# The copy of a step's accumulation bank, moved from VectorE to ScalarE

**Profile.** How to read it: one execution, slowest core, us unless ns; L and a number is a source line. 1 busy time by engine, 2 the same in 40 slices (tenths; PEclk the granted TensorE clock), 3 DMA queues, 4 the chain that set the end, 5 groups by cost and what they waited for, 6 DMA issues and landing times. The chain is left out here.

```text
span 1523.1 us, 27358 instructions
## 1 busy us (share of the span) xinstructions
PE 1283.7 (84%) x10047; PEld 565.1 (37%) x10048; DVE 721.9 (47%) x1892; ACT 1173.7 (77%) x1391; POOL 228.1 (15%) x253
## 2 busy tenths in 40 slices
PE   4159989998988998889889888989888458999897
PEld 2123323332323322333233223232222347888564
DVE  4255574237264255373762443322211477666366
ACT  2159979999988998999799989999999021888310
POOL 3000020002011011000200010000000001555475
PEclk9579999999999999999999989999999665999999
DMA  4453234224414203141352143330300090555444
GB/s 143 129 139 100 84 91 104 56 56 107 101 33 121 64 7 98 37 137 51 100 136 50 28 104 84 70 75 24 70 2 1 33 344 27 161 157 156 106 146 137
DMA packets 79858, 139.78 MB, mean 92 GB/s; under 512 B 24752, under 2 KB 48832, under 8 KB 77568
## 3 DMA queue, kind: packets, MB, share of 16 engines
q1 hardware_dynamic: 61072, 98.17, 23.2%
q0 software_dynamic: 13984, 39.02, 9.3%
q10 hardware_dynamic: 4688, 1.06, 0.3%
HBM read 98.34 MB, written 39.85 MB: 91 GB/s over the span
## 5 line engine op out<-in xcount | busy, mean ns | idle before, releaser
L666 ACT ACTIVATE a_probs<-psum 128x1024 f32<-128x1024 f32 x1088 | 1021.0, 1047 | 69.7 <-PE psum L941 58.6
L966 PE MATMUL psum<-a_probs,V 128*32 128x512 f32 (+3 forms) x5120 | 592.3, 549 | 21.0 <-DVE a_outT L713 8.7
L941 PE MATMUL psum<-q_rows,k_rows 32*128 32x512 f32 (+3 forms) x2560 | 280.2, 452 | 89.3 <-ACT a_probs L666 62.7
L707 DVE TENSOR_TENSOR a_probs<-a_probs,a_cap 128x256 f32<-128x256 f32 x512 | 198.2, 428 | 329.3 <-ACT a_probs L666 325.5
L941 PEld LDWEIGHTS psum<-q_rows,k_rows 32*128 32x128 f32 x2560 | 117.2, 185 | 373.8 <-ACT a_probs L666 278.5
L966 PEld LDWEIGHTS psum<-a_probs,V 128*32 128x32 f32 x5120 | 113.0, 109 | 179.8 <-issue 128.4
L607 POOL TENSOR_TENSOR W<-W 128x640 f32<-128x640 f32 x12 | 25.0, 2107 | 618.4 <-DVE W L806 618.4
L1392 ACT COPY work<-W 128x770 f32 x80 | 66.7, 834 | 60.1 <-DVEq L1421 40.8
L1382 POOL DMA_INDIRECT work<-xn_rows,token x80 | 75.7, 946 | 123.1 <-POOLq L1089 69.6
L1476 PE MATMUL psum<-e_xsT,work 128*128 128x128 f32 x640 | 89.1, 283 | 0.3
L1476 PEld LDWEIGHTS psum<-e_xsT,work 128*128 128x128 f32 x640 | 79.2, 195 | 5.1 <-issue 3.2
(11 more groups left out here) (179 smaller groups left out, 1108.6 us busy)
## 6 DMA issues: line engine op xcount, KB each, us to landing
q_rows<-q_parts SPq DMA_DIRECT2D x256, 64.0 KB, 2.7
k_rows<-k_parts SPq DMA_DIRECT2D x64, 256.0 KB, 5.2
q_parts<-p_outq POOLq DMA_DIRECT2D x48, 256.0 KB, 4.1
k_rows<-k_parts SPq DMA_DIRECT2D x64, 192.0 KB, 3.7
sorted_y<-work SPq DMA_DIRECT2D x80, 128.0 KB
k_rows<-k_parts SPq DMA_DIRECT2D x64, 128.0 KB, 2.5
W<-experts SPq DMA_DIRECT2D x1, 6930.0 KB, 25.5
X<-x SPq DMA_DIRECT2D x8, 512.0 KB, 11.0
```

The lines of the kernel that those rows point to most:

```text
L666: nc.scalar.activation(probs[:, u % P_BUFS], psum[:, s * 2:s * 2 + 2, :], ACT.Exp, scale=SCALE).then_inc(exp_rdy, 1)
L707: done = nc.vector.tensor_tensor(square, square, cap[:, None, :].to_broadcast([P, 2, P]), ALU.min)
L941: done = nc.tensor.matmul(out[:, at_:at_ + BLK - lo], k_rows[TILE_ROWS[head], i * P:(i + 1) * P], q_rows[TILE_ROWS[head], lo:BLK], start=( ...
L966: done = nc.tensor.matmul(psum[head * VC:(head + 1) * VC, ACC, lo:BLK], V4[:, b * QT + i, k, V_AT[h]:V_AT[h] + VC], probs[:, u % P_BUFS, h ...
```

**Timings so far.**

| | before |
|---|---|
| median of 3 runs | 1519.45 us (1519.27 to 1520.15) |
| profiled execution: time, span | 1524.88 us, 1523.1 us |
| TensorE matmul busy | 1283.7 us (84%) |
| ScalarE busy | 1173.7 us (77%) |
| VectorE busy | 721.9 us (47%) |
| GpSimd busy | 228.1 us (15%) |
| exponentials (L666) | 1088, first at 88.7 us, last at 1179.4 us |
| copies of the bank (L713) | 32, first at 104.3 us, last at 1182.6 us |

**Reference program.**

```python
q = _apply_rotary(_rms_norm(q), cos, sin) * q_gain[None, :, None, None]
k = _apply_rotary(_rms_norm(k), cos, sin)
q1, q2 = q[..., :half], q[..., half:]          # half = 8; k and v likewise
a1 = _causal_attn(q1, k1, v1, scale, mask)     # softmax(q k^T * scale, causal) v
a2 = _causal_attn(q2, k2, v2, scale, mask)
y = concatenate([a1 - lp * a2, a1 + lp * a2], axis=-1)
x = x + y.transpose(0, 2, 1, 3).reshape(bsz, seqlen, dim) @ Wo.T
...
x = x + _L0_ffn_ref(_layernorm(x), ...)
```

**Change tried.** ScalarE copies the bank, and VectorE no longer does. The copy stands in ScalarE's program ahead of the two exponentials of the unit that follows the step's last unit by three (`LAG` is 2), behind a wait that those exponentials had already; the last step's copy stands behind all of them.

```diff
@@ -647,6 +647,10 @@
+            def copy_out(n):
+                act.wait_ge(av_done, last[n] + 1)
+                nc.scalar.copy(outT[:], psum[:, ACC, :]).then_inc(ot_rdy, 1)
+
             def all_units(bounded):
                 for t, (n, pieces) in enumerate(units):
@@ -659,12 +663,16 @@
                     if t > LAG:
                         act.wait_ge(av_done, t - LAG)
+                    if t - LAG - 1 in last:
+                        copy_out(last.index(t - LAG - 1))
                     for g in range(PAIRS):
                         u = t * PAIRS + g
                         s = u % S_BUFS
                         act.wait_ge(s_rdy, u + 1)
                         nc.scalar.activation(probs[:, u % P_BUFS], psum[:, s * 2:s * 2 + 2, :],
                                              ACT.Exp, scale=SCALE).then_inc(exp_rdy, 1)
+                act.wait_ge(av_done, UNITS)
+                copy_out(len(STEPS) - 1)
 
@@ -707,10 +715,6 @@
-            def copy_out(n):
-                dve.wait_ge(av_done, last[n] + 1)
-                nc.vector.tensor_copy(outT[:], psum[:, ACC, :]).then_inc(ot_rdy, 1)
@@ -881,8 +885,6 @@
-                    if t - LAG in last:
-                        copy_out(last.index(t - LAG))
```

**Forecast.** The prediction took ScalarE's exponentials to set the pace: 15 us for 32 copies, plus 3 us for late hand-offs, minus 2 us for copies in idle gaps, so plus 16 us, 1535.5 us, range 1529 to 1545.

**Effect.** The edit cost 0.71% of the run time.

The change makes the kernel slower: 1530.59 us median of 4 (1529.75 to 1532.0) against 1519.8 us (1519.27 to 1521.0), ratio 1.0071, 95% interval 1.0053 to 1.0088, or plus 10.8 us by the medians. Timed again in more rounds it was 1532.62 us against 1518.97 us, ratio 1.0083 (1.0063 to 1.0102).

A forecast was written before the change was run, and what follows sets the result against it.

The forecast's parts named there:

- Direction and bound: Attention stretch, about 89 to 1181 us: ScalarE's exponentials set the pace, VectorE has room; slower given 0.91.
- The price of a copy: In ScalarE's stream: 0.589 us for the same shape elsewhere, about 0.48 us of pace after overlap, 15 us for 32.
- No table load beside the copies: In ScalarE's stream: the exponential's table seems to serve copies too, so no table load was expected.
- VectorE's relief: At step ends: 32 copies of 0.69 us leave VectorE, a gain claimed to be off the path.
- The late hand-off: At step ends: TensorE's next product begins about 0.9 us later, mostly hidden by scores banks; 0.1 us a step, 3 us.
- The rival of 1548 us: At step ends: each late product starves ScalarE by its whole 0.9 us, giving near 1548 us; no separate chance given.
- The sum, plus 16 us: Whole kernel: copies 15 us, late hand-offs 3 us, idle gaps minus 2 us, giving plus 16 us.
- the give-back in ScalarE's gaps: Ahead of the exponentials: some copies fall into ScalarE's 69.7 us of idle time, minus 2 us.

**Why the prediction was right.**

The forecast was plus 16 us, 1535.5 us with a range of 1529 to 1545; the measured 1530.59 us lies near its lower end.

The main cause: ScalarE's exponentials set the pace of the attention stretch, and each of the 31 copies between them holds that stream for 0.46 to 0.47 us, 14.4 us in sum. Instructions of the same shape put in the same places, on which no other engine waits, cost 15.0 us with VectorE's copy and the hand-off to TensorE left as they were (they read SBUF and hold the stream for 0.51 us each); twice as many cost 30.2 us. The change was measured at plus 10.8 us (ratio 1.0071, 1.0053 to 1.0088), and at a ratio of 1.0083 (1.0063 to 1.0102) when timed again.

- Direction and bound, that ScalarE's stream is full and TensorE and VectorE have room: right. Most steps in which the exponentials run with hardly a gap became 0.42 to 0.62 us longer, whether they have 5 units or 29.
- The price of a copy, 0.48 us from a neighbour of the same shape (589 ns) less the overlap at its ends: right, 0.465 us. The copies took 624 ns each, and the time from a copy's start to the next exponential is 0.47 us. The Trainium skill, in "ScalarE: Activation LUTs", section "What ACT_TABLE_LOAD costs", says that back-to-back activations overlap by about 93 ns; the trace shows more: the quickest exponentials, of 1.02 us, follow the last one after 0.90 to 0.91 us (447 of 1087 before), an overlap of about 0.12.
- No table load beside the copies: right, there is one load ahead of the first exponential and none in the stream, before and after. The same page of the Trainium skill, section "Table sets: the hidden batching unit", says that copy is in every set; the trace agrees.
- VectorE's relief, 22 us of work: forecast as off the path, and it is. With the work given back to VectorE for the most part (an instruction of 426 ns in place of 692) the ratio was 1.0079 instead of 1.0083, and 24 of 32 steps kept their length within 0.04 us.
- The late hand-off, forecast at 0.1 us a step: the right size, in part by luck, as the reason was wrong. The delay itself was as forecast: TensorE's product starts 0.90 us later, counted from the exponential ahead of the copy. But the text held that the scores banks hide most of such a delay. They hide some 0.4 us of it (1.21 less 0.8, an estimate from the run that follows): with the hand-off alone made late, and ScalarE's stream not held, the kernel took 1545.84 us, 26.6 us more, with 0.70 to 0.88 us more in each step in which the exponentials otherwise run with hardly a gap. What saves the change is that the copy holds the exponentials too: relative to the next of them TensorE's product starts 0.43 us later than before, not 1.21 us as in that run. Against the kernel with one instruction a step on which nobody waits, in the same place, most such steps of the change are only 0.04 to 0.10 us longer (two of them 0.2 and 0.3). As that instruction holds the stream 0.04 us longer than the copy does, the hand-off costs about 0.1 us (an estimate from these two). The two delays overlap; they don't add. The rival of 1548 us, in which each late product starves ScalarE, was near what a late hand-off costs by itself (with a delay of 1.21 us), though not in the change.
- The sum, plus 16 us: too high by 2 to 5. The term that was mis-sized is the give-back in ScalarE's gaps, put at 2 us. In the profiles its idle time between the first and the last exponential shrank by 8 to 10 us, from 68.0 or 69.7 to 60.2 or 59.7 us, mostly in three of the 32 steps. (Of the 3.2 us ahead of the copies 2.1 stand ahead of the last one, behind all exponentials.) The timed medians, against 14.4 us of slots and 3 of hand-offs, leave 4 to 7 us for it. In two of them (15 and 26, counted from 0) TensorE spent less time at its low clock: 3.4 us for 6.8 and 6.8 for 10.2. That this is why they shrank is read from the traces and not shown by a run. In the third (22) the time at the low clock was the same, and its 1.4 us were not traced to a cause.
- What stays open: the attention stretch is only 7.2 to 7.6 us longer in the profiles, the timed medians 10.8 and 13.6 us. The stretch behind the last exponential scatters by 4 us between profiles, and one step by 2.5 us between two profiles of the same kernel, so the profiles can't settle the last 3 to 6 us, nor whether the change itself shortens the low-clock spells or found them short.

**What to carry to other kernels.**

Look for the engine whose instructions follow each other without gaps, and price a move onto it by what it holds the stream (here 0.465 us for a copy of 0.62), times the number of moves, less what falls into that engine's own gaps (here it came out larger than thought); what it frees elsewhere counts only if that engine ends a wait on the path. The Trainium skill, in "TensorEngine Tiling (Array Packing)", section "PSUM Bottleneck", advises to use both ScalarE and VectorE to empty PSUM; in this stretch, with ScalarE full, leaving that work on VectorE was 11 to 14 us faster. A wait that looks hidden has to be measured in the position that it will have: a hand-off 1.2 us later relative to the pacing engine cost 0.8 us a step, one 0.4 us later about 0.1.

**What the runs showed of the hardware.**

Unexpected was how much a delay on an engine with room can cost: TensorE's products waited 37.0 us for the bank at 31 places when VectorE's copy was made to start late (8.7 us before), and that made the kernel 26.6 us slower, dearer than 31 whole instructions on the saturated engine (15.0 us). And each 3.4 us at the granted clock of 0.5 went with 1 to 2 us where the exponentials wait for scores (estimates from the lengths of steps 12 and 15 over the profiles): four scores then took 0.80 us for 0.51.
